# Attention and expert-FFN block on eight cores: order of the FFN loads on the DMA queue, and two buffers for turned LN2 tiles

### Which function is being tuned?

```python
x = x + attn(layernorm(x), Wq, Wk, Wv)          # causal, softmax(q k^T / 32) v
u = layernorm(x)
logits = cos(u, centroids) + u @ w_route.T       # 8 experts
gates = softmax(where(logits >= 2nd largest, logits, -inf))
h = gelu(einsum('sd,edh->seh', u, w1) + b1)      # exact gelu, 512 per expert
x = x + einsum('se,sed->sd', gates, einsum('seh,ehd->sed', h, w2) + b2)
```

### What was edited?

Two things, and a packing of small tiles. The group loads move on the SyncE queue: load_group(0) goes from iteration n = 28 to the beginning of n = 27, load_group(1) from q = 29 to q = 28, and from gx = 1 on the loads of group gx + 1 stand before the stores of group gx. The tile lnT and its semaphore d_ln become two of each. To make room, the small float32 tiles (bn to grec) become slices of one tile of 128x152; their values and uses stay. The stores of lnT keep their shape, 128 columns of bf16 (256 bytes) a piece.

```diff
-        lnT, _ = at("lnT", [128, D], BF16)
+        lnT = [at("lnT%d" % i, [128, D], BF16)[0] for i in range(2)]
...
-        bn = [at("bn%d" % i, [128, 12], F32)[0] for i in range(2)]
...
+        sm, _ = at("small", [128, 152], F32)
+        taken = [0]
+
+        def small(w):
+            taken[0] += w
+            return sm[:, taken[0] - w:taken[0]]
+
+        bn = [small(12) for i in range(2)]
...
-        d_ln = S("d_ln")
+        d_ln = [S("d_ln%d" % i) for i in range(2)]
...
             def ln2_turned(n):
                 v.wait_ge(e_t2, n + 1)
-                if n >= 1:
-                    v.wait_ge(e_rt, n)
-                    v.wait_ge(d_ln, 16 * n)
-                v.tensor_copy(lnT[:], ptr[:]).then_inc(e_t2c, 1)
+                if n >= 2:
+                    v.wait_ge(e_rt, n - 1)
+                    v.wait_ge(d_ln[n % 2], 16 * (n // 2))
+                v.tensor_copy(lnT[n % 2][:], ptr[:]).then_inc(e_t2c, 1)
...
             def load_group(gx):
                 g = 7 - gx
-                sp.wait_ge(d_ln, 16 * (4 * gx + 4))
+                sp.wait_ge(d_ln[0], 16 * (2 * gx + 2))
+                sp.wait_ge(d_ln[1], 16 * (2 * gx + 2))
...
             for n in range(NT):
+                if n == 27:
+                    load_group(0)
                 if n + 3 < NT:
                     reload_x(n + 3)
                 store_x2(n)
...
                 if n == 28:
-                    load_group(0)
                     load_gates(0)
...
-                    if q == 29:
+                    if q == 28:
                         load_group(1)
                         load_gates(1)
...
             for gx in range(1, NG):
-                if gx >= 2:
-                    load_group(gx)
-                    load_gates(gx)
+                if gx + 1 < NG:
+                    load_group(gx + 1)
+                    load_gates(gx + 1)
                 for tl in range(4):
                     idx = 4 * gx + tl
                     store_out(idx)
```

More of the change, by code:

```diff
@@ L135, in build @@
         gtm, _ = at("gtm", [128, 8, NEXP], BF16)
-        bn = [at("bn%d" % i, [128, 12], F32)[0] for i in range(2)]
[L137 to L151, removed]
+        sm, _ = at("small", [128, 152], F32)
[4 more added lines that the diff above has]
+        bn = [small(12) for i in range(2)]
+        mv = [small(2) for i in range(4)]
+        vv = [small(2) for i in range(4)]
+        lv = [small(2) for i in range(4)]
+        rs = [small(2) for i in range(4)]
+        nm = [small(1) for i in range(4)]
+        rr = [small(1) for i in range(4)]
+        cr = small(1)
+        rt16 = small(16)
+        logit = [small(8) for i in range(2)]
+        top8 = [small(8) for i in range(2)]
+        negm = [small(1) for i in range(2)]
+        expl = [small(8) for i in range(2)]
+        gated = [small(8) for i in range(2)]
+        gsum = [small(1) for i in range(2)]
+        grec = [small(1) for i in range(2)]
         cst, _ = at("cst", [NEXP, 4], F32)
@@ L317, in route @@
                 for kd in range(KD):
-                    mm = pe.matmul(prl, lnT[:, kd * 128:(kd + 1) * 128],
+                    mm = pe.matmul(prl, lnT[n % 2][:, kd * 128:(kd + 1) * 128],
                                    cw[:, kd * 16:kd * 16 + 16],
@@ L819, in store_ln2 @@
                         :, :, tl * 128:(tl + 1) * 128],
-                    in_=lnT[:].rearrange("p (kd c) -> p kd c", kd=KD)).then_inc(d_ln, 16)
+                    in_=lnT[n % 2][:].rearrange("p (kd c) -> p kd c", kd=KD)).then_inc(d_ln[n % 2], 16)
             def store_gates(gi):
```

### Where does the old version spend its time?

How to read it: one execution, slowest core, us unless ns; L and a number is a source line. 1 busy time by engine, 2 the same in 40 slices (tenths; PEclk the granted TensorE clock), 3 DMA queues, 4 the chain that set the end, 5 groups by cost and what they waited for, 6 DMA issues and landing times.

```text
span 1844.3 us, 23218 instructions; the slowest of 8 cores (1818.9 to 1844.3 us)
## 1 busy us (share of the span) xinstructions
PE 1697.5 (92%) x8864; PEld 826.8 (45%) x8864; DVE 412.0 (22%) x1134; ACT 368.6 (20%) x678; POOL 93.8 (5%) x90
## 2 busy tenths in 40 slices
PE   4999999999999999939999979979979799799799
PEld 2544456465656555414444434434434344344343
DVE  4624002031223233423222112011111021120120
ACT  1333321312121212112203003012021030130220
POOL 2312000010001011110000000000000000000000
PEclk9999999999999999767899989989989899899899
DMA  9723003142344374485130120120210301201101
GB/s 199 187 63 104 1 13 75 29 88 73 68 93 89 76 158 91 123 183 119 54 96 23 46 92 1 58 80 1 72 66 24 114 1 46 92 1 69 69 1 69
DMA packets 75164, 133.91 MB, mean 73 GB/s; under 512 B 37016, under 2 KB 45336, under 8 KB 73008
## 3 DMA queue, kind: packets, MB, share of 16 engines
q1 hardware_dynamic: 59344, 109.34, 18.7%
q0 software_dynamic: 15712, 23.09, 8.6%
HBM read 113.49 MB, written 42.01 MB: 84 GB/s over the span
## 4 chain that ended last, share of the span: by engine, by line
PE 86%; DMA 10%; DVE 2%; issue 1%; POOL 1%; SPq 0%; DVEq 0%; ACT 0%; POOLq 0%; ACTq 0%
PE psC L354 25%; PE psA L374 12%; PE psB L374 12%; PE psC L282 9%; DMA ln2t_scr<-lnT 4%; PE psB L282 4%; PE psA L307 3%; PE psA L306 3%; PE psB L308 3%; DMA lt<-ln2t_scr 3%; PE psC L268 3%; PE psB L229 3%; PE psA L229 3%; PE psC L252 1%; DMA wv_s<-wvT 1%; PE psB L268 1%
## 5 line engine op out<-in xcount | busy, mean ns | idle before, releaser
L354 PE MATMUL psC<-lt,w 128*128 128x512 bf16 x2048 | 466.7, 392 | 92.0 <-DMA lt<-ln2t_scr 92.0
L354 PEld LDWEIGHTS psC<-lt,w 128*128 128x128 bf16 x2048 | 205.1, 100 | 352.2 <-issue 147.1
L689 ACT ACTIVATE hT<-psC,b1s 128x512 bf16<-128x512 f32 x256 | 175.9, 687 | 744.5 <-PE psC L354 744.5
L374 PE MATMUL psA<-w,hT 128*128 128x512 bf16 x1024 | 225.4, 381 | 0.0
L374 PE MATMUL psB<-w,hT 128*128 128x512 bf16 x1024 | 224.1, 379 | 0.0
L563 DVE TENSOR_TENSOR hT<-hT,gbc 128x512 bf16<-128x512 bf16 x256 | 108.9, 425 | 437.8 <-ACT hT L689 416.2
L282 PE MATMUL psC<-qb,xT 128*128 128x512 bf16 (+3 forms) x768 | 166.1, 370 | 0.0
L306 PE MATMUL psA<-vK,pT 128*128 128x344 bf16 x528 | 164.6, 312 | 0.0
L307 PE MATMUL psA<-vK,pT 128*128 128x344 bf16 x528 | 164.6, 312 | 0.0
L308 PE MATMUL psB<-vK,pT 128*128 128x337 bf16 x528 | 163.5, 310 | 0.0
L374 PEld LDWEIGHTS psA<-w,hT 128*128 128x128 bf16 x1024 | 99.7, 98 | 122.1 <-issue 7.4
(11 more groups left out here) (83 smaller groups left out, 993.3 us busy)
## 6 DMA issues: line engine op xcount, KB each, us to landing
xb<-x SPq DMA_DIRECT2D x64, 512.0 KB, 5.1
x_scr<-xb SPq DMA_DIRECT2D x32, 512.0 KB, 7.7
xo<-x_scr SPq DMA_DIRECT2D x32, 512.0 KB, 3.3
out<-xo SPq DMA_DIRECT2D x32, 512.0 KB, 2.6
w<-w1s POOLq DMA_DIRECT2D x8, 1024.0 KB, 25.2
ln2t_scr<-lnT SPq DMA_DIRECT2D x32, 256.0 KB, 5.5
w<-w2s POOLq DMA_DIRECT2D x8, 1024.0 KB, 15.0
lt<-ln2t_scr SPq DMA_DIRECT2D x8, 1024.0 KB, 6.7
```

The lines of the kernel that those rows point to most:

```text
L354: mm = pe.matmul(psC[:, (hk % 2) * 512:(hk % 2) * 512 + 512], w1[:, kd, hc * 128:(hc + 1) * 128], lt[:, kd, :], start=(kd == 0), stop=(kd ...
L374: pe.matmul(pv[tl % 2][:, half * 512:(half + 1) * 512], lhs, w2[:, hc, half * 512:(half + 1) * 512], start=(p == 0), stop=False)
L689: s.activation(hT[:, hc, :], psC[:, (hk % 2) * 512:(hk % 2) * 512 + 512], AF.Gelu, bias=b1s[:, hc:hc + 1]).then_inc(e_ge, 1)
```

### How long did it take before?

| what | value |
|---|---|
| time, median of 3 runs | 1830.61 us (1829.58 to 1846.06) |
| profiled execution: time | 1845.8 us |
| its span, slowest core (0) | 1844.3 us |
| spans of the 8 cores | 1818.9 to 1844.3 us |
| TensorE (PE) busy | 1697.5 us, 92% |
| VectorE (DVE) busy | 412.0 us, 22% |
| ScalarE (ACT) busy | 368.6 us, 20% |
| mean granted TensorE clock, core 0 | 0.955 |

### What did the forecast say?

TensorE was taken to bound the kernel, waiting for data where the change acts. Savings of 71.5 + 11 + 13 + 12 = 107 us from 1830.6 gave 1,724 us, range 1,702 to 1,748.

### What happened to the run time?

The edit saved 5.9% of the run time.

The changed kernel takes 1725.28 us (median of 4 runs, 1723.79 to 1726.36), the kernel before 1830.09 us in the same comparison: a ratio of 0.941, 95% interval 0.937 to 0.945; by the medians it is 104.8 us less. The profiled execution has spans of 1716.1 to 1722.2 us on the eight cores.

What follows compares the result with a forecast made beforehand.

Steps and rivals of the forecast that it cites:

- two of the terms before FFN group 1: Before FFN group 1: 13 us saved by the second buffer, 12 us by the earlier first lt load.
- The main cause: FFN group boundaries: loading lt ahead of the group's four stores removes all six TensorE waits, 71.5 us.
- The clock after a gap: Hidden matmuls after each boundary gap: 57.12 us against 55.36 without one, so 6 x 1.8 = 11 us more saved.
- The term for the second buffer: Before the FFN: TensorE's two gate waits, 16.7 us, stand behind the LN2 copy; 13 us counted as saved.
- The term for the first load: FFN start: first lt load issued earlier but meeting crowded transfers; 12 of its 20.5 us wait counted as saved.
- the crowd of transfers: Before the FFN: the earlier first lt load (13.47 us) meets the same crowded transfers, so only 12 of 20.5 us saved.
- The sum: Whole kernel: 71.5 + 11 + 13 + 12 = 107 us saved, from 1830.6 to 1,724 us.
- The rival that did not come: Other FFN groups: TensorE granted 0.81 without rests, about 1,920 us; given little, slower by over 1%: 0.03.

### Why was the prediction right?

The prediction was 1,724 us, and the kernel takes 1725.28 us. The direction, the cause and the sum were right; two of the terms before FFN group 1 were mis-sized, and that their errors cancelled was luck.

**The main cause, as predicted.** In the old order, the queue reached the load of the next FFN group's input (lt) only after the last output store of the present group and the x2 load that waits for it, so TensorE stood still at six boundaries, 64.5 us in all on core 3 (71.4 us on core 0). With only these loads (and the gates' loads behind them) moved ahead of the stores, and nothing else changed, the kernel took 1750.6 us: 81.4 of the 104.8 us. With the load behind the third of the four stores it took 1725.38 us, the same as ahead of all four; so the wait came from what stands from the last store on, and not from the stores before it.

**The clock after a gap, as predicted.** Beside the waits themselves the prediction counted 11 us for slow matmuls after each. On core 3 the FFN stage from group 1 on became 78.7 us shorter, 64.5 us of it waiting; the other 14.2 us are matmuls that ran slower after a gap: the 256 hidden matmuls of a group took 57.5 to 57.8 us after one, and 55.36 us in every group from the first on in the changed kernel, so 2.4 us at each (the prediction had 1.8 us, from core 0). In the kernel before the granted clock was 0.74 over the 20 us around a boundary (1060 to 1080 us, core 3), with TensorE idle for 10.6 us of them. In the changed kernel it is 1.00, the 2.4 GHz level, over the stretch from 830 to 1600 us. The Trainium skill says in "TensorE: Matmul & The Clock Gate", section "Why this matters for your kernels", that idle gaps of TensorE between bursts of matmuls, when they are long enough, drop its clock; by that rule the work after a gap is slower too, and the trace agrees, with the 2.4 us.

**The term for the second buffer, too small.** The prediction took 13 us for the second buffer for turned LN2 tiles, from two waits of TensorE for the gates that came to 16.7 us. There were four such waits in the kernel before, 24.1 us on core 0 and 27.4 us on core 3: the stretch that was read began at 690 us, and two lie before it. With the two buffers alone, and all loads in the old order, the kernel took 1812.73 us, 19.3 us less.

**The term for the first load, too large.** This is the step that failed: of the first group's wait of 20.5 us for lt, the prediction counted 12 us as saved by the earlier load. The wait for that load did shrink from 20.7 to 5.1 us on core 3. But with only this load put back at its old place the kernel took 1729.86 us, so the early load is worth about 5 us. The prediction looked at one of the two tiles that the first FFN group needs. The change moved the group's input and left its gates (gbc) behind in the queue, after reloads that wait for stores; VectorE then stood until the gates landed at 806 us, with the residual of the next context tile behind it, and TensorE waited 13.4 us for that. The prediction blamed the crowd of transfers for what would be lost. The transfers were crowded (DMA share 1.08 from 760 to 780 us, where a store of 512 KB took 15.98 us), but with the gates' load moved too the kernel took 1710.87 us and this wait was gone. So the gates' place in the queue had held back another 14 us. On core 3 VectorE's first gating began at 810.0 us with the first load late, at 806.4 us in the changed kernel and at 787.2 us with the gates moved too, and from there to the end all three took 916 us.

**The sum.** Before group 1 the prediction had 13 + 12 = 25 us. On core 3 it is 25.5: 27.4 us of gate waits and 15.6 us of the wait for the first load gone, 20.5 us of new waits taken on (13.4 us for the residual behind the gates, and 7.1 us for masked scores that VectorE makes only after its LN2 copy), and about 3 us left over, which no run isolates. From group 1 on the prediction had 71.5 + 11 = 82.5 us, where the trace has 78.7 and the run with this part alone 81.4.

**The rival that did not come.** The prediction feared that without its rests TensorE would be held at a clock of 0.81 for the whole FFN stage, at about 1,920 us (its own terms, 1,724 and 190 us more, make 1,914). In the profiled execution of the kernel before, from 860 to 890 us, this clock was on cores 0 and 1 only; cores 2 to 7 had 1.00 in the same stretch. In that of the changed kernel all eight had 1.00 there and from 1100 us on. The Trainium skill knows, in "TensorE: Matmul & The Clock Gate", section "Part 1: The HAM clock gate", a limiter that takes a whole die to 13/16 of the full clock; the level fits 0.81, but here two cores of a die had it and the two others not.

### What carries over to other kernels?

On a queue that takes its transfers in order, look at what each load stands behind, not only at what it needs. A load behind a store of the last result starts when the engine is already idle; a lead as long as one output tile (12.4 us here, for a load of 8.6 us) was as good as a lead of 55.7 us. When a load moves forward, everything that the first step needs must move with it: here the gates, left behind, cost 14 us until they were moved as well.

### What did the runs show of the hardware that was not expected?

A DMA instruction on the SyncE queue can itself last long. The issue of the lt load takes 0.32 us as a rule, but in the changed kernel the first one lasted 10.42 us (from 768.05 us, with the DMA engines' share at 1.08), 10.06 us in the run with the gates moved too, and 11.11 us in the run with the group loads behind the third store; issued at 789.90 us, in the run with the load late, it took 0.38 us. During that time nothing behind it in the queue started. In the changed kernel this delayed nothing, since the reload behind it waited for a store until 782 us; with the gates' load right behind it, that load stood until 778.84 us. Why it lasted so long was not tried. The Trainium skill says in "DMA: Bandwidth & Descriptors", section "Issuing engines are not separate DMA queues", that transfers of all issuing engines share the same DMA engines and interleave; the trace agrees that these transfers met the weight loads of the GpSimd queue, which took 45.0% of the 16 engines' time from 750 to 815 us, next to 49.2% of the SyncE queue's own.
